# Graph attention over a dense adjacency matrix: masks of two neighbouring slabs in one transposed 16-bit word

### What is the reference?

```python
# x: (8192, 128) f32, adj: (8192, 8192) int32, W: (128, 128), a: (256, 1)
Wh = h @ W
a1, a2 = (a[:Fout, 0], a[Fout:, 0])
e = (Wh @ a1)[:, None] + (Wh @ a2)[None, :]
e = jnp.where(e > 0, e, ALPHA * e)          # ALPHA = 0.2
e = jnp.where(adj > 0, e, MASK_VAL)         # MASK_VAL = -9e15
attention = jax.nn.softmax(e, axis=1)
h_prime = attention @ Wh
return jax.nn.elu(h_prime)
# outer: x = _layernorm(x + <the above>, axis=-1)
```

### What does the change do?

Two neighbouring slabs form a pair. Each slab is joined as before; then the odd slab's words are shifted by two more bits and or-ed into the even slab's words, so a 16-bit word carries eight masks and a pair takes four transposes. `split` and `rest` read the pair's transposed words twice, with bits 1 and 2 for the even slab and 4 and 8 for the odd one. The value factors of the odd slabs are multiplied by a quarter, since their mask bytes stand for four times the number.

The order of the work changes with it. Pair e is transposed ahead of the products of slab 2e - 1 up to pair 10, and later ahead of those of slab 2e - 4; before it was slab n ahead of slab n - 2. ScalarE and VectorE run two slabs ahead in `normalize` and `pack` at first, and four from slab 18 on. The transposes no longer stand between the waits for the PSUM tiles at a group's start. VectorE's loop over the groups is unrolled, and a group's output is stored at the second slab of the group after the next.

```diff
@@ -34,11 +34,15 @@
     TB = 4
-    SIDE_BITS = (0x01010101, 0x02020202)
+    SIDE_BITS = (0x01010101, 0x02020202, 0x04040404, 0x08080808)
+    ODD_SCALE = 0.25
     STEEP = 1e30
     IB = 4
     PB = 4
     AHEAD = 2
+    LEAD = 4
+    LEAD_RAMP = 16
+    LATE_PAIRS = 10
     C1 = D + 1
...
@@ -150,6 +155,13 @@
         turned_words = [psT[k][:, 0:GROUP // 2].bitcast(I32).rearrange("p (c w) -> p c w", c=SC) for k in range(TB)]
+        def up_to(n):
+            return min(NG * SLABS, n + 1 + min(LEAD, AHEAD + max(0, n - LEAD_RAMP)))
+
+        def pairs_ahead_of(p):
+            return [e for e in range(1, NG * SLABS // 2)
+                    if (2 * e - 1 if e <= LATE_PAIRS else max(2 * LATE_PAIRS, 2 * e - LEAD)) == p]
+
         acc = [ps(f"acc{r}", [P, 512], F32) for r in range(RB)]
...
@@ -414,15 +427,15 @@
-            def normalize(n, m, first):
-
-                act.wait_ge(slab_landed[m % RING], 32 * (n // RING + 1))
-                if not first:
+            def normalize(n):
+
+                act.wait_ge(slab_landed[n % RING], 32 * (n // RING + 1))
+                if n >= MB:
                     act.wait_ge(pack_ready, n - MB + 1)
-                nc.scalar.activation(mask[m % MB], slab[m % RING], ACT.Sign).then_inc(mask_ready, 1)
+                nc.scalar.activation(mask[n % MB], slab[n % RING], ACT.Sign).then_inc(mask_ready, 1)
             for m in range(AHEAD):
-                normalize(m, m, True)
+                normalize(m)
...
@@ -497,12 +510,12 @@
                         elu(g - 1)
-                    if m == 15 and not first:
-                        store(g - 1)
+                    if m == 1 and g > 1:
+                        store(g - 2)
                     compare(g, m, g * SLABS + m)
-                    n = g * SLABS + m + AHEAD
-                    if n < NG * SLABS:
-                        normalize(n, n % SLABS, n < MB)
+                    n = g * SLABS + m
+                    for i in range(up_to(n - 1), up_to(n)):
+                        normalize(i)
...
@@ -611,13 +625,16 @@
             link(nc.vector.reciprocal(stat[:, WH_INV], wh_max[:, :]))
+            nc.vector.tensor_scalar(stat[:, TO_TOP_ODD], stat[:, WH_INV], V_TOP * ODD_SCALE, None, ALU.mult)
             link(nc.vector.tensor_scalar(stat[:, TO_TOP], stat[:, WH_INV], V_TOP, None, ALU.mult))
             link(nc.vector.tensor_scalar(wh[:, :, D], wh[:, :, D], 0.0, wh_max[:, 0:1], ALU.mult, ALU.add))
             dve.wait_ge(q_ready, 2)
-            nc.vector.tensor_scalar(q1[:, :], q1[:, :], stat[:, TO_TOP], None, ALU.mult).then_inc(qs_ready, 1)
-            nc.vector.tensor_scalar(q2[:, :], q2[:, :], stat[:, TO_TOP], None, ALU.mult).then_inc(qs_ready, 1)
-            dve.wait_ge(qs_ready, 2)
+            for odd, top in ((0, TO_TOP), (1, TO_TOP_ODD)):
+                for q in (q1, q2):
+                    cols = q[:, :].rearrange("p (d k c) -> p k d c", k=2, c=SC)[:, odd]
+                    nc.vector.tensor_scalar(cols, cols, stat[:, top], None, ALU.mult).then_inc(qs_ready, 1)
+            dve.wait_ge(qs_ready, 4)
...
@@ -649,41 +666,51 @@
-            def pack(n, m, first):
-
+            def pack(n):
+
+                e = n // 2
                 dve.wait_ge(mask_ready, n + 1)
-                if not first:
-                    dve.wait_ge(psT_ready, n - KB + 1)
-                low, high = mask_ints[m % MB][:, 0, :], mask_ints[m % MB][:, 1, :]
-                nc.vector.scalar_tensor_tensor(packed[m % KB][:, :], high, 1, low, ALU.logical_shift_left,
-                                               ALU.bitwise_or).then_inc(pack_ready, 1)
+                low, high = mask_ints[n % MB][:, 0, :], mask_ints[n % MB][:, 1, :]
+                if n % 2 == 0:
+                    if e >= KB:
+                        dve.wait_ge(psT_ready, e - KB + 1)
+                    nc.vector.scalar_tensor_tensor(packed[e % KB][:, :], high, 1, low, ALU.logical_shift_left,
+                                                   ALU.bitwise_or).then_inc(pack_ready, 1)
+                else:
+                    if e:
+                        dve.wait_ge(pair_ready, e)
+                    nc.vector.scalar_tensor_tensor(odd_packed[:, :], high, 1, low, ALU.logical_shift_left,
+                                                   ALU.bitwise_or).then_inc(pack_ready, 1)
+                    dve.wait_ge(pack_ready, n + 1)
+                    nc.vector.scalar_tensor_tensor(packed[e % KB][:, :], odd_packed[:, :], 2, packed[e % KB][:, :],
+                                                   ALU.logical_shift_left, ALU.bitwise_or).then_inc(pair_ready, 1)
             def compare(g, c0, m):
                 for c in range(SC // 2):
                     ins = nc.vector.tensor_scalar(above[m % IB][:, c * GROUP:(c + 1) * GROUP],
-                                                  s_row[:, bass.ds(g * GROUP, GROUP)],
+                                                  s_row[:, g * GROUP:(g + 1) * GROUP],
                                                   neg_t[:, c0 + c:c0 + c + 1], 255.0, ALU.is_gt, ALU.mult)
                 ins.then_inc(above_dve, 1)
-            def split(g, n, m, first):
+            def split(g, n):
                 dve.wait_ge(above_dve, n + 1)
                 dve.wait_ge(above_act, n + 1)
-                dve.wait_ge(psT_ready, n + 1)
-                if not first:
+                dve.wait_ge(psT_ready, n // 2 + 1)
+                if n >= PB:
                     dve.wait_ge(slab_used, n - PB + 1)
                 for q in range(2):
-                    nc.vector.scalar_tensor_tensor(sides(pos_words(g, m % PB))[:, q], turned_words[m % TB], SIDE_BITS[q],
-                                                   sides(above_words[m % IB])[:, q], ALU.bitwise_and,
-                                                   ALU.bitwise_and).then_inc(pos_ready, 1)
-
-            def rest(g, n, m):
+                    nc.vector.scalar_tensor_tensor(sides(pos_words(g, n % PB))[:, q], turned_words[n // 2 % TB],
+                                                   SIDE_BITS[2 * (n % 2) + q], sides(above_words[n % IB])[:, q],
+                                                   ALU.bitwise_and, ALU.bitwise_and).then_inc(pos_ready, 1)
+
+            def rest(g, n):
                 for q in range(2):
                     dve.wait_ge(pos_ready, 2 * n + q + 1)
-                    ins = nc.vector.scalar_tensor_tensor(sides(neg_words(g, m % PB))[:, q], turned_words[m % TB],
-                                                         SIDE_BITS[q], sides(pos_words(g, m % PB))[:, q],
+                    ins = nc.vector.scalar_tensor_tensor(sides(neg_words(g, n % PB))[:, q], turned_words[n // 2 % TB],
+                                                         SIDE_BITS[2 * (n % 2) + q], sides(pos_words(g, n % PB))[:, q],
                                                          ALU.bitwise_and, ALU.bitwise_xor)
...
@@ -725,14 +752,14 @@
                         low_values(m)
-                    split(int(not first), n, m, first and m < PB)
+                    split(g, n)
                     if m + 1 < SLABS:
                         compare(g, (m + 1) * SC, m + 1)
                     elif not last:
                         compare(g + 1, 0, 0)
-                    if not (last and m + AHEAD >= SLABS):
-                        pack(n + AHEAD, (m + AHEAD) % SLABS, False)
-                    rest(int(not first), n, m)
+                    for i in range(up_to(n - 1), up_to(n)):
+                        pack(i)
+                    rest(g, n)
                     if first and m == 0:
...
@@ -887,14 +914,13 @@
             for m in range(AHEAD):
-                pack(m, m, True)
+                pack(m)
             compare(0, 0, 0)
             path = path_of(dve)
             with dve.If(path == 1):
                 group(0, True)
-                with dve.Fori(1, NG - 1) as g:
-                    group(g, False)
-                group(NG - 1, False, True)
+                for g in range(1, NG):
+                    group(g, False, g == NG - 1)
                 for r in range(RB + 2):
...
@@ -985,13 +1011,13 @@
-            def transposes(m, chunks=range(SC)):
-
-                for c in chunks:
-                    ins = nc.tensor.transpose(turned[m % TB][:, c, :], packed_words[m % KB][:, c * P:(c + 1) * P],
+            def transposes(e):
+
+                pe.wait_ge(pair_ready, e + 1)
+                for c in range(SC):
+                    ins = nc.tensor.transpose(turned[e % TB][:, c, :], packed_words[e % KB][:, c * P:(c + 1) * P],
                                               ident_h[:, :])
-                if chunks[-1] == SC - 1:
-                    ins.then_inc(psT_ready, 1)
+                ins.then_inc(psT_ready, 1)
...
@@ -1027,25 +1053,22 @@
                             pe.wait_ge(mix_ready, taken + r)
-                            transposes(turns, range(r * SC // RB, (r + 1) * SC // RB))
```

(48 more changed lines are left out.)

### Where does the old version spend its time?

The page is one execution under the profiler, slowest core; times in us unless marked ns, Lnnn a source line. Parts: engine busy times, 40 slices in busy tenths (PEclk is TensorE's granted clock), DMA queues, the critical chain, the costliest instruction groups (busy, mean ns, idle before and its releaser), DMA issues.

```text
span 1081.3 us, 35722 instructions
## 1 busy us (share of the span) xinstructions
PE 1047.5 (97%) x13699; PEld 988.8 (91%) x13699; DVE 824.2 (76%) x2284; ACT 885.6 (82%) x1082; POOL 182.5 (17%) x201
## 2 busy tenths in 40 slices
PE   8968899999999999999999999999999999999995
PEld 8868799999999999999999999999999999999995
DVE  4799987777777777777777777777777777777775
ACT  6899797878969787887978787896978789697861
POOL 0330021120212121110212112021211202121121
PEclk9989999999999999999999999999999999999998
DMA  5787687887978787897877789698778879777820
GB/s 149 263 272 241 232 278 254 298 281 259 327 259 280 271 275 264 286 319 243 303 270 268 266 293 319 217 318 278 268 271 276 310 241 324 273 264 272 281 97 13
DMA packets 165202, 283.08 MB, mean 262 GB/s; under 512 B 9296, under 2 KB 34000, under 8 KB 165072
## 3 DMA queue, kind: packets, MB, share of 16 engines
q1 hardware_dynamic: 148288, 272.93, 74.0%
q10 hardware_dynamic: 16784, 8.20, 2.6%
HBM read 276.89 MB, written 4.19 MB: 260 GB/s over the span
## 4 chain that ended last, share of the span: by engine, by line
PE 89%; DVE 7%; issue 2%; ACT 1%; DMA 0%; POOL 0%; DVEq 0%; ACTq 0%; POOLq 0%
PE acc L1003 42%; PE acc L1000 39%; PE psT L991 5%; DVE values L628 4%; PE acc L939 1%; DVE scratch L677 1%; DVE scratch L685 1%; PE psT L927 1%; PE psT L950 1%; DVE packed L658 1%; DVE x_sign L664 0%; DMA a_in<-in_L_gnn_a_dram 0%; ACT mask L422 0%; ACT scratch L527 0%; ACT scratch L529 0%
## 5 line engine op out<-in xcount | busy, mean ns | idle before, releaser
L1003 PE MATMUL acc<-values,shared 128*128 128x129 f16 x7680 | 894.8, 221 | 0.0
L1000 PE MATMUL acc<-values,shared 128*128 128x258 f16 x3840 | 892.0, 272 | 0.0
L1003 PEld LDWEIGHTS acc<-values,shared 128*128 128x128 fp8e4 x7680 | 748.8, 98 | 50.4
L422 ACT ACTIVATE mask<-slabs 128x2048 uint8<-128x2048 int32 x256 | 488.8, 1910 | 0.2
L450 ACT ACTIVATE x_sign<-s_row,steep_t 128x512 uint8<-128x512 f32 x512 | 341.4, 721 | 108.8 <-POOL scratch L355 101.3
L1000 PEld LDWEIGHTS acc<-values,shared 128*128 128x128 fp8e4 x3840 | 377.0, 98 | 0.0
L677 DVE SCALAR_TENSOR_TENSOR shared<-psT,x_sign 128x256 int32<-128x256 int32 x480 | 181.4, 419 | 210.9 <-PE psT L991 205.6
L664 DVE TENSOR_SCALAR x_sign<-s_row,neg_t 128x512 uint8 (+1 forms) x512 | 270.6, 570 | 0.0
L685 DVE SCALAR_TENSOR_TENSOR shared<-psT,shared 128x256 int32<-128x256 int32 x480 | 179.3, 415 | 0.0
L991 PE MATMUL psT<-ident_h,packed 128*128 128x128 f16 x1024 | 106.0, 219 | 17.1 <-DVE scratch L685 16.0
L658 DVE SCALAR_TENSOR_TENSOR packed<-mask 128x256 int32<-128x256 int32 x256 | 108.4, 424 | 0.0
(11 more groups left out here) (99 smaller groups left out, 455.7 us busy)
## 6 DMA issues: line engine op xcount, KB each, us to landing
slabs<-in_adj_dram SPq DMA_DIRECT2D x512, 512.0 KB, 4.8
x_sign<-in_x_dram SPq DMA_DIRECT2D x16, 256.0 KB, 2.8
scratch<-in_x_dram ACTq DMA_DIRECT2D x16, 256.0 KB, 3.1
out_dram<-scratch ACTq DMA_DIRECT2D x15, 256.0 KB, 2.3
out_dram<-scratch SPq DMA_DIRECT2D x4, 64.0 KB, 2.1
w_in<-in_L_gnn_W_dram ACTq DMA_DIRECT2D x1, 64.0 KB, 2.1
a_in<-in_L_gnn_a_dram ACTq DMA_DIRECT2D x1, 1.0 KB, 3.5
```

The source lines that it names most:

```text
L422: nc.scalar.activation(mask[m % MB], slab[m % RING], ACT.Sign).then_inc(mask_ready, 1)
L1000: mm(acc[r][:, 0:2 * C1], pos[:, at:at + P], values_of[:, 0:2, :], start=start, stop=False, skip_group_check=True)
L1003: ins = mm(acc[r][:, 2 * C1:3 * C1], neg[:, at:at + P], values_of[:, k, :], start=False, stop=stop and k == 3, skip_group_check=True)
```

### What were the times without the change?

| | |
|---|---|
| median of 3 executions | 1082.66 us (1082.04 to 1083.08) |
| the profiled execution: its own time / span of its trace | 1083.08 us / 1081.3 us |
| busy: PE / DVE / ACT | 1047.5 us (97%) / 824.2 us (76%) / 885.6 us (82%) |
| PE transposes of the mask words (L991) | 1024 |
| PE products of the masks (L1000 and L1003) | 4096 and 8192 |
| DVE shift-and-or (L658) | 256, 424 ns each |
| DMA | 262 GB/s mean |
| share of the chain that ended last | PE 89%, DVE 7% |

### What was predicted before the run?

The prediction took TensorE (PE) to bound the kernel from the second group on. Its terms were 1082.7 - 26.4 + 4 + 1.5 = 1061.8 us; it predicted 1061 us, range 1056 to 1069 us.

### Faster or slower?

The edit saved 1.6% of the run time.

| | before | after |
|---|---|---|
| median of 4 executions | 1082.45 us | 1065.18 us (1063.6 to 1066.24) |
| ratio, 95% interval | | 0.9839 (0.9822 to 0.9856) |
| the profiled execution: its own time / span | 1083.08 / 1081.3 us | 1066.24 / 1064.4 us |
| PE transposes of mask words | 1024 | 512 |
| DVE shift-and-or | 256 | 256 and 128 joins |

What follows compares the result with a forecast made beforehand.

Steps and rivals of the forecast that it cites:

- PE sets the pace from the second group on, and half the transposes are its own time saved: 26.4 us: Fifteen PE-bound groups, 240 slabs: 512 fewer transposes save 0.11 us a slab, about 26.4 us.
- DVE can pay for the joins in the fifteen groups: Later groups: VectorE idles 205.6 us waiting for transposes; 128 joins of about 424 ns take 54 us, under 4 us per group.
- The first group is DVE's, and eight joins cost 4 us there: First group: VectorE always busy, PE waits for it; eight joins add 3.4 us, with dependent ones' extra 4 us.
- The group starts without transposes to fill the waits cost 1.5 us together: Fifteen group starts, where transposes had filled the waits for PSUM tiles: 0.1 us allowed for each, 1.5 us.
- PE could stand still for the read-out of all four tiles at each start, 30 us in all: Each group's start: PE stops about 2 us, giving 1090 us; chance of slower by over 0.2% was 0.05.
- ScalarE and the DMA engines close, but not limits: At 3.78 us per slab: ScalarE busy 87% and DMA engines 85% of the time, from 85% and 83%.

### Why the prediction came out as it did

The prediction was 1061 us, with a range of 1056 to 1069 us; the kernel took 1065.18 us. The direction and the range held. The number came nearer than its terms: 6.1 us more than forecast were lost around the start of the second group, and 2.2 us more gain and 0.4 us less cost of the joins hid part of that.

- *PE sets the pace from the second group on, and half the transposes are its own time saved: 26.4 us.* Right, and this is the main cause of the measured outcome. A slab went from 3.895 to 3.776 us, 28.6 us in fifteen groups. With the same number of transposes put back on PE, joins and order left as changed, a slab took 3.887 us and the kernel 1093.9 us. The 2 us beyond 26.4 are what was left of the gain in that kernel, 0.008 us a slab, and so belong to the new order and the deeper lead; which of the two was not tried.
- *DVE can pay for the joins in the fifteen groups.* Right for one join a pair, but by a smaller margin than the average said. With each join done twice the kernel took 8.5 us more, 4.2 us of it in gaps of 0.3 us once in a group.
- *The first group is DVE's, and eight joins cost 4 us there.* Right: 0.45 us a pair, 3.6 us.
- *The group starts without transposes to fill the waits cost 1.5 us together.* This is the step that failed, both in size and in place. At 14 of 15 starts nothing was lost. At the first, PE stopped for 3.96 us instead of 1.10, then ran its next 5.5 us at half clock, and stopped once more for 2.09 us at slab 20: 2.9 + 2.6 + 2.1 = 7.6 us. The missing transposes were not the reason for most of it. ScalarE's extra masks for the deeper lead stood ahead of its read-out of the first group's sums, and waited for a DVE still at its slow pace; DVE then stood idle for 1.66 us until the read-out let its combine go. With the change to the deeper lead moved four slabs later on all engines, and the transposes still missing from the waits, the stop was 1.87 us, the clock held, and the kernel took 1060.7 us. In that kernel it is DVE, with a join ahead of its combine, that keeps the stop above 1.10 us.
- *PE could stand still for the read-out of all four tiles at each start, 30 us in all (the forecast's strongest way to a slower kernel).* It came at one start of fifteen, and there the combine was late mainly for ScalarE's copies.
- *ScalarE and the DMA engines close, but not limits.* Right: 686.59 us of 800 for ScalarE (86%) and a DMA share of 0.83, with PE busy throughout.

The terms as measured: 28.6 - 3.6 - 2.9 - 2.6 - 2.1 = 17.4 us, against 17.3 us between the medians. They were read from one trace of each kernel, whose spans differ by 16.9 us. The half clock is explained by PE standing still: with PE given 64 idle transposes during the stop, the products that followed ran at 1.00 in the traced execution, at the same DMA load. The Trainium skill says under "TensorE: Matmul & The Clock Gate", in the section on the HAM clock gate, that the gate has two states, 1.2 and 2.4 GHz, and that how busy TensorE has been sets which of them it is in. This trace agrees: 0.50 for the products after the stop of 3.96 us, and 1.00 again from 148 us on.

Left open: the stop at slab 20 was read from the traces and not taken away by itself. Ahead of it DVE stood idle for 5.40 us, for the transposes of pair 9, which PE runs only behind the products of slab 16. DVE's timeline of the changed kernel:

```profile
149.20 0.76 DVE L704 SCALAR_TENSOR_TENSOR shared<-psT,x_sign 128x256 int32<-128x256 int32 x2 [5.40 <-PE psT L1018]
```

That DVE therefore had no lead to spend when two pairs fell due at once is argued and not tried. With the deeper lead begun four slabs later a wait of 1.4 us remained at the place where it begins.

### What carries over to other kernels?

Where a deeper lead is ramped up, look at what stands behind the ramp in each engine's program order: here two early masks ahead of one read-out cost 5.5 us, a third of the net gain, and moving the ramp by four slabs won back 4.5 us. An engine's average slack says little of a place where its work bunches; doubling a cheap operation shows where the slack really ends. Split a gain into what the removed work gives and what the new work costs by putting the removed work back as idle work: 28.7 us of gain and 11.1 us of cost stood behind 17.3 us. Then look at the pace as well as the time: 26.6 of the 28.7 us were in the pace of the slabs, and most of the rest was a longer stop, with half clock after it, than the changed kernel has.

### What did the hardware show?

- A stop of PE can cost two thirds as much again afterwards: 3.96 us of waiting were followed by 5.5 us at half clock, 2.6 us lost. Not every stop did this: after 2.09 us (the changed kernel at slab 20) and after 1.87 us (the deeper lead begun later) the clock stayed at 1.00. After 2.60 us (each join done twice) and 2.75 us (the transposes put back), both at slab 20, it fell to 0.50.
- Transposes alone kept the clock up: after 64 of them in 3.73 us, with no other work on PE, the products ran at 1.00.
- Some DVE operations stretch when GpSimd works beside them, and others do not. DVE's and then GpSimd's timeline of the changed kernel:

```profile
515.32 0.88 DVE L691 TENSOR_SCALAR x_sign<-s_row,neg_t 128x512 uint8<-128x512 f32 x2
...
518.00 0.76 DVE L704 SCALAR_TENSOR_TENSOR shared<-psT,x_sign 128x256 int32<-128x256 int32 x2
518.68 2.06 DVE L691 TENSOR_SCALAR x_sign<-s_row,neg_t 128x512 uint8<-128x512 f32 x2
```

```profile
518.09 1.04 POOL L351 TENSOR_TENSOR scratch<-mean_wh,empty 128x512 f32<-128x512 f32 x1 [29.95 <-DVE rden L734]
519.21 1.25 POOL L352 TENSOR_TENSOR scratch<-scratch 128x512 f32<-128x512 f32 x1
```

The same two compares (L691) take 0.88 us alone and 2.06 us beside GpSimd's epilogue; the two splits (L704), which read one operand from PSUM, take 0.76 us beside it, as at 514.64 without it. With each join done twice, a pack, which has both inputs in SBUF, took 1.50 us beside GpSimd instead of 0.42 us. The Trainium skill's page "SBUF — State Buffer", in its section "SBUF: two separate sides", has GpSimd share a pair of ports with those VectorE instructions that run in a 2-port mode or have two SBUF inputs, and one side holds the pair for a whole instruction. The rows agree with that as to which operations stretched, and no run here tested it alone.
